# Biased attention logits kept in the score banks instead of a buffer

**Trace summary.** The page is one execution under the profiler, slowest core; times in us unless marked ns, Lnnn a source line. Parts: engine busy times, 40 slices in busy tenths (PEclk is TensorE's granted clock), DMA queues, the critical chain, the costliest instruction groups (busy, mean ns, idle before and its releaser), DMA issues.

```text
span 346.9 us, 5538 instructions; the slowest of 8 cores (337.2 to 346.9 us)
## 1 busy us (share of the span) xinstructions
PE 238.1 (69%) x1815; PEld 189.7 (55%) x1815; DVE 217.6 (63%) x1125; ACT 98.3 (28%) x288; POOL 19.1 (6%) x51
## 2 busy tenths in 40 slices
PE   5999999999999797989930000000642589999872
PEld 4856668899999453977920000000621167999551
DVE  0366753554343776482577999999998885543554
ACT  0467840522211887514133000000000001330660
POOL 2000001000004100100101000000000000002100
PEclk9999999999999999999875555555575558888896
DMA  7998999300006900000000000000100000000000
GB/s 183 265 359 239 260 328 335 96 0 2 0 2 159 318 11 2 1 2 2 2 0 16 18 1 0 1 1 8 25 10 0 0 1 2 0 3 0 3 0 8
DMA packets 11998, 23.07 MB, mean 67 GB/s; under 512 B 3385, under 2 KB 5569, under 8 KB 11586
## 3 DMA queue, kind: packets, MB, share of 16 engines
q1 hardware_dynamic: 11970, 22.73, 22.0%
HBM read 22.03 MB, written 0.07 MB: 64 GB/s over the span
## 4 chain that ended last, share of the span: by engine, by line
PE 49%; DVE 32%; issue 9%; ACT 5%; DMA 2%; POOL 1%; SPq 0%; POOLq 0%; DVEq 0%; ACTq 0%
PE bank L293 9%; PE bank L690 7%; DVE arena L1204 7%; DVE best L1200 6%; DVE best L1194 5%; PE bank L676 4%; PE bank L371 4%; ACT probs L448 3%; DVE arena L1375 3%; PE bank L355 3%; PE bank L567 3%; PE bank L1478 3%; PE bank L1467 3%; PE bank L393 2%; DMA arena<-w_wk 2%
## 5 line engine op out<-in xcount | busy, mean ns | idle before, releaser
L293 PE MATMUL bank<-ident 128*128 128x128 f32 x342 | 52.7, 316 | 71.7 <-DVE arena L1204 69.5
L293 PEld LDWEIGHTS bank<-ident 128*128 128x128 f32 x342 | 49.3, 228 | 73.2 <-issue 69.9
L1194 DVE TENSOR_TENSOR best<-arena 64x16 f32<-64x16 f32 x158 | 26.6, 168 | 8.0 <-DMA arena<-arena 2.3
L690 PE MATMUL bank<-xnT,arena 128*128 128x256 f32 x128 | 29.2, 381 | 0.6 <-DVE work L757 0.6
L371 PE MATMUL bank<-ident,probs 128*128 128x128 f32 x160 | 24.9, 290 | 6.8 <-ACT probs L448 5.1
L1204 DVE TENSOR_TENSOR_SCAN arena<-best,arena 64x17 f32<-64x17 f32 x158 | 29.2, 185 | 0.1
L448 ACT ACTIVATE probs<-logit,nmx 128x256 f32<-128x256 f32 x48 | 24.0, 500 | 14.6 <-DVE nmx L489 12.7
L371 PEld LDWEIGHTS bank<-ident,probs 128*128 128x128 f32 x160 | 17.7, 145 | 16.6 <-ACT probs L448 12.7
L690 PEld LDWEIGHTS bank<-xnT,arena 128*128 128x128 f32 x128 | 23.7, 190 | 4.0 <-DVE work L757 1.0
L355 PE MATMUL bank<-work 64*128 64x256 f32 x160 | 22.3, 404 | 0.0
L1200 DVE STREAM_SHUFFLE best<-arena 64x1 f32<-64x1 f32 x156 | 22.3, 143 | 0.0
(11 more groups left out here) (290 smaller groups left out, 401.5 us busy)
## 6 DMA issues: line engine op xcount, KB each, us to landing
arena<-w_g SPq DMA_DIRECT2D x1, 2176.0 KB, 12.0
arena<-w_u SPq DMA_DIRECT2D x1, 2176.0 KB, 18.7
arena<-w_d SPq DMA_DIRECT2D x1, 2176.0 KB, 23.1
arena<-w_w SPq DMA_DIRECT2D x1, 2048.0 KB, 17.8
arena<-w_gate SPq DMA_DIRECT2D x1, 1792.0 KB, 13.5
arena<-w_up SPq DMA_DIRECT2D x1, 1792.0 KB, 18.1
arena<-w_wk SPq DMA_DIRECT2D x1, 512.0 KB, 5.6
arena<-w_wq SPq DMA_DIRECT2D x1, 512.0 KB, 7.7
```

The costliest lines, as they stand in the source:

```text
L293: pe.matmul(bk[:, 0:P], ident[:, :], ident[:, :], start=True, stop=True)
L690: last = pe.matmul(bk[n % 2][:, c * S:(c + 1) * S], wt[:, o:o + P], xnT[:, :], start=True, stop=True)
L1194: dve.tensor_tensor(best[:, s % 2, 1:BW], cost3[:, s, 1:BW], cost3[:, s, 0:W], ALU.min).then_inc(sm_["best_ready"], 1)
```

**Timings so far.**

| what | value |
|---|---|
| time, median of 3 runs | 348.48 us (347.62 to 371.0) |
| the profiled execution's own time | 349.02 us |
| its span on the slowest core | 346.9 us |
| spans of the 8 cores | 337.2 to 346.9 us |
| busy in the span: PE, DVE, ACT | 238.1, 217.6, 98.3 us |
| attention of layer 1, 110.9 to 138.2 us: busy PE, DVE, ACT; clock | 22.94, 18.66, 20.71 us; 1.00 |
| attention of layer 3, 321.2 to 338.9 us: busy PE, DVE, ACT; clock | 14.02, 9.89, 10.64 us; 0.90 |

**Computes.**

```python
# layer 1 (Q, K with rotary embedding; 256 queries, 256 keys, 16 heads of 8)
scores = jnp.einsum('bhqd,bhkd->bhqk', Q, K) * scale
scores = scores + _alibi_slopes(H)[None, :, None, None] * dist[None, None]
scores = jnp.where(mask, scores, -jnp.inf)
attn = jax.nn.softmax(scores, axis=-1)
out = jnp.einsum('bhqk,bhkd->bhqd', attn, V)
# layer 3
scores = jnp.einsum('bhsk,bhtk->bhst', q, k) / jnp.sqrt(jnp.asarray(HD, q.dtype))
scores = jnp.where(mask[:, None, :, :] == 0, -jnp.inf, scores)
attn = jax.nn.softmax(scores, axis=-1)
```

**Modification.** VectorE writes the biased logits over the scores in their bank, and ScalarE reads them there, as layer 0 does with its scores. So VectorE's wait for the exponents of two units earlier and the `link.empty()` go away, and TensorE, before it writes scores over those of two pairs earlier, waits in all attentions for the exponents, where in the narrow ones it waited for the extrema.

```diff
@@ att_pe
                     if p >= 2:
 
-                        pe.wait_ge(sm_[a + ("_exp" if wide else "_nmax")], 2 * p - 2)
+                        pe.wait_ge(sm_[a + "_exp"], 2 * p - 2)
@@ att_act
-                            src = scores_at[u % 4][:, lo:hi] if wide else logit[:, u % 2, lo:hi]
+                            src = scores_at[u % 4][:, lo:hi]
                             last = act.activation(probs[:, u % 2, lo:hi], src, ACT.Exp,
@@ att_dve
-                    if u >= 2:
-
-                        dve.wait_ge(sm_[a + "_exp"], u - 1)
-                    link.empty()
                     for n in range(2):
 
                         h, t = part(a, u, n)
                         lo, hi = n * S, (n + 1) * S
                         last = dve.tensor_tensor_reduce(
-                            out=logit[:, u % 2, lo:hi], in0=scores_at[u % 4][:, lo:hi],
+                            out=scores_at[u % 4][:, lo:hi], in0=scores_at[u % 4][:, lo:hi],
                             in1=bias[:, t * S:(t + 1) * S], scale=slopes[h], scalar=3e38, op0=ALU.add, op1=ALU.min,
```

**Predicted.** No engine was taken as full; pairs of units going round TensorE, VectorE and ScalarE set the pace. Gains of 1.1 and 0.5 us less 0.6 us made 1.0 us net: 347.4 us, range 345.8 to 349.2.

**Outcome.** Run time went down by 0.8%.

The changed kernel takes 345.67 us (median of 9 runs, 345.14 at the lowest), the kernel before 349.18 us beside it. The ratio is 0.992, with a 95% interval of 0.990 to 0.994: 0.8% faster, or 2.8 us of the 348.5 (2.1 to 3.5). 1.1 us was forecast. Some runs of each kernel, at 363 to 371 us, fell into a disturbed state; the ratio leaves them out, and so it is not that of the two medians.

The account below looks back on a forecast made before the run.

Parts of the forecast that it names:

- The drain ahead of the extremum: Attentions of layers 1 and 3: removing it saves 0.19 us once in two pairs, six times, 1.1 us.
- VectorE's wait for the exponents and TensorE's stronger wait: Attentions of layers 1 and 3: the first is removed; the second costs nothing, as earlier transposes already waited for those exponents.
- The place of the logits: Attentions of layers 1 and 3: ScalarE reads a bank, gaining 0.5 us; VectorE writes there, costing 0.6 us.
- shorter exponents: ScalarE, layers 1 and 3: 480 ns from a bank against 500 ns, 4 x 20 ns in six rounds, 0.5 us gained.
- VectorE's write to the bank: Layers 1 and 3: priced by no row; 0.05 us allowed for each of two operations in a round, 0.6 us lost.
- The bound by ScalarE's waits: Layer 1's attention: ScalarE waited 2.2 us for maxima after its first wait; a faster VectorE can give back no more.
- The rival: Writing the bank being read lengthens VectorE's operations from 0.42 to about 0.7 us: about 350.2 us; no separate chance given.

**Why the prediction was right in its direction and too small.**

The forecast was 1.1 us less (its sum came to 1.0), 347.4 us with a range from 345.8 to 349.2; the change gave 2.8 us, and its median of 345.67 us lies just under the low end. The main cause of the 0.8% is the shorter rounds of the two narrow attentions (layers 1 and 3), half from the missing drain (VectorE's wait for a semaphore of its own) and half from the place of the logits, which ScalarE now reads in the score bank. In stage times (from the first extremum to the output projection) the change takes layer 1's attention from 26.5 to 25.5 us and layer 3's from 14.4 to 13.9; with 0.15 us at each start (scores to the first extremum 1.32 and 1.35 us before, 1.17 and 1.20 after) that is 1.8 us on every core whose clock holds. The rest of the 2.8 us fits TensorE's clock, which falls in some attentions of the kernel before and in none seen of the changed one, but that is not shown.

**The drain ahead of the extremum: right in kind, sized too high.** The forecast was 0.19 us on the path, saved once in two pairs of units, 1.1 us in all. VectorE's distance from the end of the scores fell from 0.21 to 0.04 us. With the drain alone taken out of the kernel before, the stages fell to 25.95 and 14.2 us: 0.75 us together, not 1.1, and that kernel was 0.4% faster.

**VectorE's wait for the exponents and TensorE's stronger wait cost next to nothing: right.** A kernel with four buffers in SBUF, which needs neither the drain nor a wait for recent exponents, takes 25.85 and 14.15 us, under 0.1 us less in each than the one without the drain alone. TensorE's stronger wait was not run by itself; in the changed kernel's layer 1 the score matmuls wait for exponents nowhere, and their weight loads stand idle for the same 2.0 us as before.

**The place of the logits: the step that was mis-sized.** The forecast gave 0.5 us for shorter exponents and took 0.6 us for VectorE's write to the bank, a net loss of 0.1. The changed kernel with the drain put back had 26.05 and 14.05 us, so that the place alone gained 0.4 us in each attention, 0.75 to 0.8 us where a loss of 0.1 was forecast. The cost was sized well: the path from VectorE's start to ScalarE's grew from 0.81 to 0.90 us. The gain was not. The exponents were compared by their durations, 500 and 480 ns; but in the changed kernel one starts before the row of the last has ended (112.00 + 0.48 against 112.46), and what counts is from start to start. The kernel before, then the changed one:

```profile
113.17 0.51 ACT L448 ACTIVATE probs<-logit,nmx 128x256 f32<-128x256 f32 x1 [5.00 <-DVE nmx L489]
...
113.68 0.49 ACT L448 ACTIVATE probs<-logit,nmx 128x256 f32<-128x256 f32 x1
...
114.17 0.49 ACT L448 ACTIVATE probs<-logit,nmx 128x256 f32<-128x256 f32 x1
```

```profile
112.00 0.48 ACT L448 ACTIVATE probs<-bank,nmx 128x256 f32<-128x256 f32 x1 [4.79 <-DVE nmx L485]
...
112.46 0.47 ACT L448 ACTIVATE probs<-bank,nmx 128x256 f32<-128x256 f32 x1
...
112.91 0.47 ACT L448 ACTIVATE probs<-bank,nmx 128x256 f32<-128x256 f32 x1
```

From the first to the third start it is 1.00 us and 0.91 us: 45 ns for each exponent, not 20. By the forecast's own sum 45 ns would make 1.1 us of exponents less 0.6 us of writes, 0.5 us net; the rest of the 0.75 stays unexplained. That the total of the sum, 1.0 us, came as near as it did to the 1.5 us that the two stages lost is in part luck: the drain was set too high by 0.35 us, which hid part of what the place was set too low. The Trainium skill, "VectorE: DVE Perf Modes", section on the TRN2 errata, states for ScalarE a fixed part of 224 cycles with an SBUF source and 172 with a PSUM source, at 1.2 GHz; the difference of 52 cycles is, as an estimate from that page, 43 ns. The trace agrees with its 45 ns.

**The bound by ScalarE's waits was the wrong place to look.** The forecast took ScalarE's 2.2 us of waits for maxima in layer 1 as the most that could come back from VectorE. These waits grew to 2.4 us (7.2 less 4.8), while the stage lost 1.0: ScalarE's own work became shorter, and TensorE's wait for exponents fell from 2.8 to 1.8 us.

**The clock was missed.** The forecast had no term for it. Behind the first scores of an attention TensorE waits for the first exponents. In the kernel before it idles there for 1.43 and 0.33 us in layer 1; then, on some cores, the granted clock falls to half (0.50 from 114.70 to 118.10 us on one of them, the lower of its two levels, 1.2 of 2.4 GHz), eight instructions of score matmuls take 2.08 us instead of 1.13, and the stage takes 1.1 to 1.4 us longer. In five profiles, two of the kernel before and one of each of the three variants, with 1.46 to 1.76 us of idle time there in two pieces, 14 of 80 attentions were slow (eight cores, two attentions each). In two profiles of the changed kernel, which idles for 1.15 and 0.26 us, 0 of 32 were slow. With that idle time of the kernel before filled by matmuls, 0 of 16 were slow; at a rate of 14 in 80, each attention taken by itself, that would come by chance about once in twenty such profiles. What in that place the clock answers to, the runs do not take apart. The Trainium skill, "TensorE: Matmul & The Clock Gate", Part 1 (the HAM clock gate), tells of a gate with two settings, half and full rate, which activity opens; the trace agrees with its 0.50 and 1.00.

What the clock is worth in the measured time stays open. About 1 us is left over when the 1.8 us of the stages are taken from 2.8, the size of one slow stage; but the time is that of the slowest of eight cores, and the slow stages are not always on that core. In the first profile of the kernel before they were on its two slowest (346.9 and 346.3 us), in the second on its two fastest (340.7 and 340.5). Between the slowest cores of the two kernels' first profiles, 346.9 and 343.3 us, the 3.6 us are 1.0 from an earlier start of layer 1's attention, 1.1 and 1.7 in the attentions of layers 1 and 3 with their starts, the slow stage among them, and 0.2 us lost in between. On other cores the stretch between the attentions holds a rival: where its granted clock was 0.70 to 0.72, it took (to the first scores of layer 3) 176.6 to 177.5 us in two profiles of the kernel before and 176.3 to 177.0 in two of the changed one, 12 cores each, 177.1 and 176.5 in the mean. The change touches nothing there; the clock came back earlier (from 144 to 148 us after the output projection it was 0.60 to 0.83 before, 0.73 to 0.99 after), and whether by the change or by chance was not tested. A filler of the right length was not tried.

The rival, that a write into the bank being read would lengthen VectorE's operation from 0.42 to 0.7 us, did not come true: 0.43 to 0.47 us, and 0.38 us from start to start, where it was 0.345.

**What to carry to other kernels.**

Compare the costs of an operation in two places by the distance of the starts in a run of them, and on the path that paces the stage, not by the durations of the rows. In a loop over three engines a cut on any of them can come back as a shorter wait of the next one: read what the pacing engine waits for (here TensorE for exponents) before bounding a gain. Look at the granted clock by stage and by core: a short idle time ahead of dense matmuls cost 1.1 to 1.4 us where the clock fell behind it, and a change that shortens the idle time may gain that too.

**What was not expected of the hardware.**

VectorE's 128x256 fp32 operation with its result in the bank that it reads takes 464 ns where the result in SBUF took 421, and reading out its accumulated extremum 140 ns instead of 83; from start to start it is only 37 ns more (0.382 against 0.345 us). A semaphore that VectorE raises itself and then waits for (the drain) delayed an operation on fresh scores by 0.17 us (0.21 less 0.04). TensorE's clock fell to half in the middle of an attention with 13.10 us of busy time in 15, after two pauses of 1.43 and 0.33 us, on two cores of eight, while the same pauses left the other six at full clock.
